# Cross-attention with a routed expert layer: another order of the head, of the turns and of the last scores

## The edit

Head: the loads of Wo, Wg, bo and the gates move from ScalarE's DMA queue to SyncE's, and behind the laying of the first batches. Wk is loaded in two halves; batch 0's keys are projected, split and laid by halves (even heads first, then odd heads, and its scores follow that order). VectorE, not GpSimd, computes the low parts of batch 0. The first query parts are laid by ScalarE's queue. The transposes of xn for batches 1 to 7 and the Q projection of batch 1 move from ahead of the first scores into stages 0 and 1.

Q's bias: from batch 2 on the rank-one f32 matmul becomes one bf16 matmul over 128 rows, of which three hold the three bf16 parts of the bias (GpSimd makes them once) and the rest are zero.

Middle stages: the heads, projections, evacuations and halves of probabilities times V get other slots, by tables; the long pieces of VectorE's work (turn, inversion, scaling, turn back, sums of the layernorm) are spread over slots with maxima between them, where they were two blocks. The turned maxima go to another PSUM bank and are read by VectorE, where it was ScalarE.

Last stages: stages 6 and 7 take two units of transposed scores in a slot, so that batch 6's attention and its product with Wo end within stage 7. The last batch's maxima are split, turned and laid in two halves of eight heads, and half of its transposed scores are done within stage 7. Routing is by batches 0 to 5, then 6, then 7 (it was 0 to 4, 5 and 6, then 7). Behind the scatter the last batch's product with Wo, its transposes, logits and places stand later among the experts' products.

```diff
-HEADS = ((0, 1), (2, 3), (), (4, 5), (6,), (7, 8), (9, 10), (11,), (12, 13), (14, 15), (), ())
-ROUTED = ((0, 5), (5, 7), (7, 8))
+HEADS = ((0, 1), (2, 3), (4, 5), (6, 7), (), (8, 9), (10,), (11, 12), (), (13, 14, 15), (), ())
+FIRST_HEADS = ((0, 1), (2, 3), (4,), (5, 6), (7,), (8, 9), (10,), (11, 12), (13, 14), (15,), (), ())
+LATE_HEADS = ((0, 1, 2), (3,), (4, 5), (6, 7), (8, 9), (), (10, 11, 12), (13, 14), (15,), (), (), ())
+K_AT, Q_AT, V_AT = ((4, 5), (0, 1)), ((4, 6), (2, 3)), ((9, 10, 11), (7, 9, 10))
+PV_AT, WO_AT, X2T_AT, LOGITS_AT, MAX_AT = (0, 6), 5, 0, 3, 11
+HI_AT, MID_AT, VE_AT, X2E_AT = ((7, 8), (2, 3)), ((9, 11), (6, 7)), ((11, 11), (9, 9)), 0
+LATE_PV_AT, LATE_TURN_AT, LATE_WO_AT, LATE_ADD_AT = (4, 8), (10, 11), 11, 11
+LAST_SPLIT_AT, LAST_MAX_AT, LAST_X2T_AT, LAST_LOGITS_AT = (3, 8), (3, 9), 3, 3
+TOP_AT, EXP_AT, PLACES_AT, GATES_AT = 3, 4, 4, 4
+REST_AT, TURN_AT, SUMS_AT, SCALE_AT, BACK_AT, ADD_AT, STAT_AT, SPLIT_AT = ((6, 7), (5, 5)), 1, 1, 2, 3, 6, (9, 11), 9
+UNIT = tuple((n,) for n in range(UNITS))
+TWO_UNITS = tuple((2 * n, 2 * n + 1) if n < HALF else () for n in range(UNITS))
+LAST = B - 1
+FIRST_OF_LAST = ((), (), (), (), (), (), (), (0,), (1,), (2, 3), (4,), (5,))
+ROUTED = ((0, 6), (6, 7), (7, 8))
 SENT = B - 1
+def heads_in(t, n):
+    return (FIRST_HEADS if t == 0 else HEADS if t + 2 < B else LATE_HEADS)[n]
+def at(table, t):
+    return table[1 if t else 0]
+def units_in(t, n):
+    return (UNIT if t + 2 < B else TWO_UNITS)[n]
...
-            sp.dma_start(wk_sb[:, :, :], wk.rearrange("c p n -> p c n")).then_inc(s_wk, 16)
+            wk_v = wk.rearrange("c p n -> p c n")
+            sp.dma_start(wk_sb[:, :, 0:128], wk_v[:, :, 0:128]).then_inc(s_wk, 16)
             load_ctx(0)
-            sp.dma_start(x_sb[:, 1:3, :], x.rearrange("b p d -> p b d")[:, 1:3, :]).then_inc(s_x12, 16)
+            sp.dma_start(wk_sb[:, :, 128:D], wk_v[:, :, 128:D]).then_inc(s_wk2, 16)
             sp.dma_start(wv_sb[:, :, :], wv.rearrange("c p n -> p c n")).then_inc(s_wv, 16)
             load_ctx(1)
+            sp.dma_start(x_sb[:, 1:3, :], x.rearrange("b p d -> p b d")[:, 1:3, :]).then_inc(s_x12, 16)
             sp.dma_start(x_sb[:, 3:B, :], x.rearrange("b p d -> p b d")[:, 3:B, :]).then_inc(s_xrest, 16)
             sp.wait_ge(s_pad, 2)
-            lay(0)
+            def lay_first_keys(m, laid):
+                for part, ready in enumerate((s_hi, s_mid, s_lo0)):
+                    sp.wait_ge(ready, 1 + 2 * m)
+                    for j in range(NPROD):
+                        if K_PART[j] == part:
+                            sp.dma_start(k6[j:128:APART, 0, m:H:2, :], parts_k[:, 0, part, m, :])\
+                              .then_inc(laid, 16)
+            lay_first_keys(0, s_laid[0])
+            sp.wait_ge(s_mid, 2)
+            lay_queries(0, 1)
+            sp.wait_ge(s_lo0, 2)
+            lay_queries(0, 2)
+            lay_first_keys(1, s_odd)
             load_ctx(2)
+            for n, g in enumerate((gx, gf)):
+                sp.dma_start(gate_sb[:, n:n + 1], g.partition_broadcast(NQ)).then_inc(s_gate, 16)
+            sp.dma_start(bo_sb[:, :], bo.partition_broadcast(NQ)).then_inc(s_bo, 16)
             sp.wait_ge(s_pad, 4)
             lay(1)
+            sp.dma_start(wo_sb[:, :, :], wo).then_inc(s_wo, 16)
+            sp.dma_start(wg_sb[:, :, :], wg.rearrange("c p e -> p c e")).then_inc(s_wg, 16)
...
-                mm = pe.matmul(at, bq_sb[:, cols], ones_row[:, :], start=False, stop=True)
+                if b < 2:
+                    mm = pe.matmul(at, bq_sb[0:1, cols], ones_row, start=False, stop=True)
+                else:
+                    mm = pe.matmul(at, bq_rows[:, cols], ones_b[:, :], start=False, stop=True)
...
-            def scores(b, h):
-                if h == 0:
+            def scores(b, i):
+                h = order_of(b)[i]
+                if i == 0:
                     pe.wait_ge(s_laid[b % RING], LAID * (b // RING + 1))
-                if 16 * b + h >= 2:
-                    pe.wait_ge(s_max, 16 * b + h - 1)
-                if h == 0 and b > 0:
-                    pe.wait_ge(s_mrows, b)
-                pe.matmul(sc[h % 2][0:NQ, 0:NK], q6[0:MAXROW, b % RING, h, :], k6[0:MAXROW, b % RING, h, :],
+                if h == 1 and b == 0:
+                    pe.wait_ge(s_odd, 16 * NPROD)
+                if 16 * b + i >= 2:
+                    pe.wait_ge(s_max, 16 * b + i - 1)
+                pe.matmul(sc[i % 2][0:NQ, 0:NK], q6[0:MAXROW, b % RING, h, :], k6[0:MAXROW, b % RING, h, :],
                           start=True, stop=True).then_inc(s_sc, 1)
             def turn_max(b):
                 pe.wait_ge(s_mp, b + 1)
-                pe.matmul(sc[0][0:2 * H, 0:NQ], mparts[:, :, :].rearrange("p j h -> p (j h)"),
+                if b >= 2:
+                    pe.wait_ge(s_x1, b - 1)
+                pe.matmul(turned_max, mparts[:, :, :].rearrange("p j h -> p (j h)"),
+                          ident_b[:, :], start=True, stop=True).then_inc(s_mT, 1)
+            def turn_last_max(part):
+                pe.wait_ge(s_mp, LAST + part + 1)
+                if part == 0:
+                    pe.wait_ge(s_ve, 2 * B)
+                pe.matmul(pj[0:H, part, 0:NQ], last_parts[:, part, :, :].rearrange("p j h -> p (j h)"),
                           ident_b[:, :], start=True, stop=True).then_inc(s_mT, 1)
...
             pe.wait_ge(s_wk, 16)
             pe.wait_ge(s_dconst, 1)
             project_k(0, 0)
-            project_k(0, 1)
+            pe.wait_ge(s_ident, 1)
+            turn_xn(0)
             pe.wait_ge(s_wq, 32)
             pe.wait_ge(s_xnTe, 1)
             project_q(0, 0)
             project_q(0, 1)
+            pe.wait_ge(s_wk2, 16)
+            project_k(0, 1)
             pe.wait_ge(s_wv, 16)
             for n in range(NCH):
                 project_v(0, n)
-            turn_xn(1)
-            pe.wait_ge(s_cones, 1)
+            pe.wait_ge(s_cones, 2)
             project_k(1, 0)
             project_k(1, 1)
-            pe.wait_ge(s_xnTe, 2)
-            project_q(1, 0)
-            project_q(1, 1)
-            for n in (2, 3, 4):
-                turn_xn(n)
             pe.wait_ge(s_ve, 2)
-            for t in range(B + 1):
-                front, attend = t < B, t >= 1
-                ahead = t + 2 < B
+            for t in range(B):
                 if t == 1:
                     pe.wait_ge(s_wo, 16)
                     pe.wait_ge(s_wg, 16)
-                if t == B:
-                    break
...
+                    if t == 0 and n == 0:
+                        turn_xn(1)
+                    if t == 0 and n == 1:
+                        pe.wait_ge(s_xnTe, 2)
+                        project_q(1, 0)
+                        project_q(1, 1)
+                    if t + 2 < B:
+                        for m in range(2):
+                            if n == at(K_AT, t)[m]:
+                                project_k(t + 2, m)
+                        if n == at(Q_AT, t)[0]:
+                            if t == 0:
+                                pe.wait_ge(s_bq, 1)
+                                turn_xn(2)
+                                turn_xn(3)
+                            if t == 1:
+                                turn_xn(4)
+                                pe.wait_ge(s_xnTe, len(XN_TURNS) - 1)
+                            if t == 5:
                                 pe.wait_ge(s_xnTe, len(XN_TURNS))
-                            project_q(t + 2, n - 3)
-                    if t + 1 < B and n in (7, 8, 9):
-                        if n == 7:
-                            pe.wait_ge(s_rest, min(2 * t + 6, 2 * B))
+                        for m in range(2):
+                            if n == at(Q_AT, t)[m]:
+                                project_q(t + 2, m)
...
+            turn_xn2(LAST - 1)
+            for u in range(HALF, UNITS):
+                scores_T(LAST, u)
+                if u == HALF:
+                    half_of_probs_v(LAST, 0)
+                if u == HALF + 1:
+                    logits(LAST - 1)
+                if u == HALF + 4:
                     places(1)
-            half_of_probs_v(B - 1, 1)
+            half_of_probs_v(LAST, 1)
...
-            act.dma_start(bq_sb[:, :], bq).then_inc(s_wq, 16)
-            for n, g in enumerate((gx, gf)):
-                act.dma_start(gate_sb[:, n:n + 1], g.partition_broadcast(NQ)).then_inc(s_gate, 16)
-            act.dma_start(bo_sb[:, :], bo.partition_broadcast(NQ)).then_inc(s_bo, 16)
-            act.dma_start(wo_sb[:, :, :], wo).then_inc(s_wo, 16)
-            act.dma_start(wg_sb[:, :, :], wg.rearrange("c p e -> p c e")).then_inc(s_wg, 16)
+            act.dma_start(bq_sb, bq[0, :].partition_broadcast(3)).then_inc(s_wq, 16)
...
+                    if 2 <= t < LAST:
+                        if n == TURN_AT:
+                            turn_heads(t - 2)
+                        if n == SUMS_AT:
+                            invert_sums(t - 2)
```

(115 more changed lines are left out.)

330 lines of the change are left out of this document (214 added, 116 removed).

## The computation

```python
# x (8, 112, 256), ctx (8, 375, 192); 16 heads of 16; 8 experts
def attention(query, ctx):                      # query = layernorm(x)
    q = query @ Wq + bq; k = ctx @ Wk + bk; v = ctx @ Wv + bv    # split in heads
    attn = softmax(q @ k.T * 16 ** -0.5)
    return (attn @ v) @ Wo + bo
def ffn(x):                                     # x = layernorm(x), 896 tokens
    probs = softmax(x @ wg); idx = argmax(probs)
    mask = one_hot(idx) * (place of the token in its expert < 112)
    gate = sum(probs * mask)
    return gate * (x @ W[idx].T + b[idx])       # 0 for a token past the capacity
x = x + tanh(g_xattn) * attention(layernorm(x), ctx)
x = x + tanh(g_ffn) * ffn(layernorm(x))
```

## Where the time went without the edit

| | before |
|---|---|
| time, median of 3 (lowest to highest) | 236.82 us (236.16 to 237.24) |
| profiled execution: its own time / its span | 239.49 us / 237.6 us |
| mean granted TensorE clock | 0.914 |
| TensorE matmuls busy | 182.1 us (77%) |
| VectorE busy | 129.5 us (55%) |
| ScalarE busy | 83.4 us (35%) |
| GpSimd busy | 71.1 us (30%) |
| chain that ended last | PE 53%, DVE 17%, DMA 10%, ACT 6%, issue 6%, POOL 4% |

### One profiled run, no edit

How to read it: one execution, slowest core, us unless ns; L and a number is a source line. 1 busy time by engine, 2 the same in 40 slices (tenths; PEclk the granted TensorE clock), 3 DMA queues, 4 the chain that set the end, 5 groups by cost and what they waited for, 6 DMA issues and landing times.

```text
span 237.6 us, 4443 instructions
## 1 busy us (share of the span) xinstructions
PE 182.1 (77%) x1727; PEld 135.0 (57%) x1727; DVE 129.5 (55%) x315; ACT 83.4 (35%) x179; POOL 71.1 (30%) x80
## 2 busy tenths in 40 slices
PE   0953976669879898998988989679467787366894
PEld 0642644447757685775776768468345676245641
DVE  6124368625656846673764684764465434506653
ACT  0440143114543662544355366326202456022100
POOL 7174267800550510330060042030006501403540
PEclk9996898879999999999999999999758779959799
DMA  6697066730017606704640840589400600274110
GB/s 194 182 197 177 0 156 174 178 98 0 3 25 184 186 3 152 213 30 103 153 140 17 196 132 1 136 246 311 129 0 12 185 23 19 65 199 139 49 53 19
DMA packets 25526, 26.60 MB, mean 112 GB/s; under 512 B 9520, under 2 KB 23723, under 8 KB 25394
## 3 DMA queue, kind: packets, MB, share of 16 engines
q1 hardware_dynamic: 23360, 23.29, 37.3%
q0 software_dynamic: 944, 2.28, 3.1%
q10 hardware_dynamic: 1202, 0.76, 1.4%
HBM read 9.26 MB, written 5.29 MB: 61 GB/s over the span
## 4 chain that ended last, share of the span: by engine, by line
PE 53%; DVE 17%; DMA 10%; ACT 6%; issue 6%; POOL 4%; SPq 2%; ACTq 0%; another core or an unknown queue 0%; DVEq 0%; POOLq 0%
PE pj L365 10%; PE pj L382 8%; PE sc L395 8%; PE sT L411 8%; DMA q<-mrows 7%; DVE nmax L788 5%; PE misc L440 3%; PE pj L575 3%; DVE rest_k L778 3%; PE pj L374 3%; PE pj L375 2%; ACT parts_k L627 2%; PE sT L581 1%; SPq L337 1%; PE pv L426 1%
## 5 line engine op out<-in xcount | busy, mean ns | idle before, releaser
L788 DVE TENSOR_REDUCE nmax<-sc 112x1 f32<-112x375 f32 x128 | 66.5, 542 | 52.5 <-PE sc L395 52.0
L667 ACT ACTIVATE prob<-sT 125x448 f32<-125x448 f32 x96 | 51.7, 543 | 82.8 <-PE sT L411 79.4
L395 PE MATMUL sc<-k,q 126*112 126x375 bf16 x128 | 42.5, 357 | 13.7 <-DVE nmax L788 12.5
L411 PEld LDWEIGHTS sT<-q,k 128*125 128x125 bf16 x384 | 35.7, 146 | 19.6 <-DMA q<-mrows 10.2
L411 PE MATMUL sT<-q,k 128*125 128x112 bf16 x384 | 39.0, 232 | 8.5 <-DMA q<-mrows 7.3
L977 POOL TENSOR_SCALAR ve<-mv 112x1 f32<-112x1 f32 (+2 forms) x11 | 2.6, 234 | 99.8 <-DVE mv L821 96.3
L395 PEld LDWEIGHTS sc<-k,q 126*112 126x112 bf16 x128 | 15.9, 134 | 24.8 <-DVE nmax L788 20.0
L365 PE MATMUL pj<-ctx_sb,wk_sb 128*128 128x375 f32 x64 | 27.1, 557 | 0.0
L426 PE MATMUL pv<-prob,v_sb 125*32 125x112 f32 x768 | 23.3, 270 | 0.0
L986 POOL TENSOR_TENSOR parts_k<-rest_k,parts_k 128x750 bf16<-128x750 f32 x8 | 12.5, 1562 | 35.0 <-ACT parts_k L627 35.0
L382 PE MATMUL pj<-wv_sb,ctx_sb 128*125 128x256 f32 x84 | 22.8, 395 | 0.0
(11 more groups left out here) (117 smaller groups left out, 216.0 us busy)
## 6 DMA issues: line engine op xcount, KB each, us to landing
k<-parts_k SPq DMA_DIRECT2D x48, 187.5 KB, 3.2
q<-parts_q SPq DMA_DIRECT2D x48, 56.0 KB, 2.7
ctx_sb<-in_ctxT SPq DMA_DIRECT2D x8, 281.2 KB, 4.0
wT_sb<-in_wT SPq DMA_DIRECT2D x8, 256.0 KB, 3.0
slots<-xin SPq DMA_DIRECT2D x1, 1799.0 KB, 8.4
xin<-slots SPq DMA_DIRECT2D x8, 112.9 KB, 2.2
be_sb<-in_be SPq DMA_DIRECT2D x1, 896.0 KB, 13.1
xin<-slots SPq DMA_DIRECT2D x8, 112.0 KB, 3.0
```

What stands on the lines that cost most here:

```text
L395: pe.matmul(sc[h % 2][0:NQ, 0:NK], q6[0:MAXROW, b % RING, h, :], k6[0:MAXROW, b % RING, h, :], start=True, stop=True).then_inc(s_sc, 1)
L411: mm = pe.matmul(st[n % 2][0:CK, j * NQ:(j + 1) * NQ], k6[:, b % RING, h, c * CK:(c + 1) * CK], q6[:, b % RING, h, :], start=True, stop=True)
L667: nc.scalar.activation(prob[0:CK, n, :], st[n % 2][0:CK, 0:4 * NQ], ACT.Exp, scale=SCALE).then_inc(s_p, 1)
L788: nc.vector.tensor_reduce(nmax[:, h:h + 1], sc[h % 2][0:NQ, 0:NK], axis=AX.X, op=ALU.max, negate=True).then_inc(s_max, 1)
```

## Expected

TensorE was taken to bound the middle stages, chains between engines the head and last stages. Gains of 7, 3, 2.5 and 5 us less 0.5 us lost gave 17 us, so 220 us, range 212 to 228.

## Measured

Change in run time: -8.3%.

The changed kernel takes 217.49 us (median of 4, 216.70 to 220.39), the one before 237.03 us (median of 4 then). The ratio is 0.917, with a 95% interval of 0.912 to 0.922: about 19.5 us less. A ratio is worked out from the single runs, slow ones left out, so it can differ by some 0.002 from the quotient of the medians. The forecast was 220 us, with a range of 212 to 228.

What follows compares the result with a forecast made beforehand.

Steps and rivals of the forecast that it cites:

- The total and its range: Whole kernel: gains less the loss behind the scatter sum to 17 us, so 220 us, range 212 to 228.
- The head: Start through stage 1: rstd waits, ScalarE's load issues and 1.01 us of transposes leave the path; 7 us gained net.
- The step up to the first scores: Start of the kernel: first scores begin near 20 us instead of 29.84 us, once K of batch 1 is projected.
- what comes back: Stages 0 and 1: moved transposes, Q projection and first-stage waits for laid rows give back about 3 us.
- Q's bias: Five or six stages: two f32 pieces of 0.47 us become bf16, saving about 0.6 us a stage, 3 us in all.
- Spreading VectorE's work and the turned maxima: Five stages: spread blocks and turned maxima off the scores' bank recover 0.5 us of TensorE idle each, 2.5 us.
- Last stages: From 170 to 204 us: batch 6 ended and half the last transposed scores inside stage 7 save 5 idle us.
- Behind the scatter: After the scatter: only the order changes; work that ran during the round trip now stands behind it, 0.5 us lost.
- The way to a slower end: Two transposed units a slot starve PE, maxima waits grow 2 us a stage, clock stays 0.67; near 239 us; slower 0.04.

## Review

### Why the prediction was right in the whole, and where its steps missed

**Main cause.** The gain of 19.5 us (237.03 to 217.49 us, ratio 0.917, interval 0.912 to 0.922) is made in the middle stages, in TensorE's time. Their period fell from 19.83 to 16.11 us, and from the maxima of batch 0 to those of batch 5 the traces differ by 17.25 us. TensorE was busy for 17.84 us of such a stage before and idle for 2.0 us. After, it is busy for all of the 16.11 us. Three parts of the change, each taken back alone, lose 2.87 us a stage (VectorE's pieces spread between the maxima), 0.92 us (Q's bias in bf16) and 0.82 us (the slots of the K and Q projections), and all three together 3.76 us: the whole of the stage's gain.

The largest of the three is VectorE's order. With only its long pieces put back in blocks (turn, inversion, scaling and turn back in one; sum with x and statistics in another; both rests in a third), the changed kernel took 231.13 us, ratio 0.977: 0.060, or 14.2 us, lost. In blocks, one maximum of a stage comes late, and TensorE, with both banks of scores full, waits 1.52 us. The stage's last maxima are split late, beside an instruction of GpSimd, and it waits another 0.79 us. These blocks cost more than the ones of before did, so this is not the order's share of the gain: TensorE waits 2.4 us a stage for VectorE in that kernel, and waited 1.2 us for it before. With all three parts taken back it waits 1.6 us. VectorE was never the busy engine (12.2 of 16.1 us after), so its share of busy time did not show this; the wait of TensorE's scores for a maximum did.

**The total and its range** held: 220 us was forecast, 212 to 228, and 217.49 us measured. But two large misses cancel in part in that sum, 6.5 us too much for the head and some 12 us too little for the middle stages, so part of its closeness is luck. Its terms gave 17 us, and the two traces differ by 22.7 us; the profiled execution of the kernel before was 2.5 us slower than the median.

**The head: 7 us were forecast, and the traces show 0.5 us.** The step up to the first scores was right: they begin at 17.99 us, not at 29.84 us, and about 20 us was forecast; in the traces of six other kernels with this head they begin at 17.86 to 21.84 us. The step that failed is what comes back, put at 3 us in stages 0 and 1. The maxima of batch 0 are laid at 47.17 us, before at 47.64 us, and in the six others at 46.92 to 49.20 us: none of them shows a gain of more than 0.7 us. Between the first scores and that mark the traces hold:

- 29.18 us after, TensorE busy 21.19 and idle 8.0, at a granted clock of 0.71;
- 17.80 us before, TensorE busy 12.37 and idle 5.4, at a granted clock of 0.90.

So 8.8 us of the 11.4 us are more time of busy TensorE and 2.6 us are more idle time. The transposes of xn and one Q projection moved in. The same V projection takes 634 ns a matmul in place of 498 ns; in middle stages at a granted clock of 1.00, that is 2.4 GHz, it takes 383 ns. A mean of 0.71 means that a good part of the stretch ran at 1.2 GHz; the clock fell from 1.00, up to 18 us, to 0.68 in the 13.5 us behind it, in which TensorE was busy for only 9.23 us. Work moved behind the first scores ran there between waits for maxima (6.7 us in all, before 3.1 us). Another trace of the same head (that of the kernel with the last product with Wo put back, an edit far behind the head) had a granted clock of 0.93 between its first scores and the mark. It took 25.08 us there, TensorE busy 16.63 and idle 8.45. So at no lower clock than before 7.3 of the 11.4 us remain, 4.3 us more busy time and 3.0 us more idle time, by the moved work and its waits; the lower clock is worth some 4 us at most.

**Stage 1 and GpSimd.** Another part of what the early stages lose is a collision of VectorE with GpSimd that the change made longer. VectorE's cast of the maxima took 3.27 us in stage 0 and 3.14 us in stage 1, beside a long piece of GpSimd each time. Before it took 1.02 and 1.12 us, as it began only about 1 us ahead of the end of the same pieces. With GpSimd's two long pieces begun only behind the maxima, the casts took 0.17 us, stage 1 fell from 17.65 to 14.82 us (that stage took 20.23 us in the trace of a kernel whose edit does not touch it) and the kernel to 214.05 us, ratio 0.900 against 0.917. The Trainium skill, page "SBUF — State Buffer", section "SBUF: two separate sides", says that VectorE shares its second pair of SBUF ports with GpSimd under an exclusive lock: where an instruction of VectorE needs that pair (one in a 2-port mode, which a cast can be), the one that starts first holds it for its whole instruction and the other is blocked. The traces agree: both casts ended within 0.05 us of GpSimd's piece, while a maximum read from PSUM beside the same piece took its usual 0.55 us. No row shows in which mode the cast ran, so the lock is the page's reason and not one that these runs prove; that GpSimd's piece was the cause, they do.

**Q's bias: 3 us were forecast, about 4.5 us measured.** The saving was put at 0.6 us a stage; by the durations that it took, two pieces of 0.47 us against two bf16 ones of 0.11 us, it would have been 0.7 us. With the f32 bias alone restored the period was 17.03 us, 0.92 us more, and the kernel took 221.98 us, ratio 0.937. The step undersized the piece, as it took durations and not the time until the next matmul starts: the next matmul starts 0.05 us behind a bf16 bias and 0.40 us behind an f32 one, and the Q pair ahead of it takes 0.43 us in place of 0.52 us.

**Spreading VectorE's work and the turned maxima: 2.5 us were forecast, and this with the order of TensorE is where most of the gain was:** from the maxima of batch 0 to those of batch 5 the traces differ by 17.25 us, some 12.5 us of it beside the bias. The step counted half a microsecond of idle time in each of five stages, though 2.2 us of idle time stood in the 20 us that it had looked at. All of it went, and TensorE's busy time fell by 1.7 us a stage too, of which the bias is 0.9 us. The other 0.8 us went with the waits: it came back in part with each of the two orders put back (0.4 us with VectorE's blocks, 0.25 us with K and Q later). The order of TensorE has its share. With K and Q projections a slot later, so that the stage's first transposed scores no longer stand behind a K projection, TensorE waited 0.6 us a stage for the DMA of the maxima again, the period was 16.93 us and the kernel took 224.41 us, ratio 0.949. With this, the blocks and the f32 bias all put back, the period was 19.87 us, as before to 0.04 us, and the kernel took 240.46 us, ratio 1.019. So these three account for the middle stages' period, though their single losses add to 4.61 us where together they are 3.76 us, so no single share of the gain is known. The other bank and reader of the turned maxima, and the slots of the heads, were not taken back by themselves; with them in place the old period still returned.

**Last stages: 5 us were forecast, and the traces show 7.2 us** from the maxima of batch 5 to the last scatter, 56.82 to 49.58 us. TensorE's busy time there hardly fell (41.30 to 40.47 us), its idle time did (15.5 to 9.1 us). In the traces of four other kernels with the same last stages the stretch is 50.10 to 51.11 us, which is still 5.7 to 6.7 us less than before. No run took the late order apart, so which part of it gained this is not shown.

**Behind the scatter: 0.5 us of loss was forecast, and the traces show 2.3 us.** The direction was right, the size was not. All six traces with the changed order take 34.55 to 35.07 us there, against 32.77 us before. The granted clock in the first 10 us was 0.50 in four of them and 0.66, as before, in two, which took 34.55 and 34.76 us. So 1.8 to 2.0 us of the loss stand at the same clock, and the lower one is worth at most 0.5 us. With the last batch's product with Wo put back ahead of the experts, where TensorE was waiting for the tokens' round trip, the stretch took 31.86 us. So the changed order and not the clock of those 10 us is the main cause. That it is the product with Wo rests on one trace: the clock behind the first 10 us was 1.00 there and 0.91 in the six, and how much of the 2.7 to 2.9 us it is stays open. The time of that kernel, 217.02 us, ratio 0.914 (0.905 to 0.922), can't be told from the changed kernel's.

**The way to a slower end** that was named, two units of transposed scores a slot starving TensorE and the clock staying at 0.67, did not come: the clock of the stretch up to the last scatter was 0.90, before 0.85.

### What to carry to other kernels

Where one engine (here TensorE) fills two buffers that another, much less busy one must empty, look at the longest run of the other's remaining work, not at its share: a block of 1.8 us in front of a maximum cost 1.5 us of TensorE in every stage of the kernel with the blocks. Count the whole idle time of the bounding engine in the repeated stage as what an order can win, 2 us of 20 here, and count every removed piece of it in full once no slack is left. A stage that starts earlier has gained nothing until the next fixed mark comes earlier: here work moved behind the first scores came back as busy time and waits, 7.3 us of it even at a granted clock of 0.93.

### What the runs showed of the hardware

A cast of 112x16 elements on VectorE, 0.17 us alone, took 3.27 and 3.14 us beside a GpSimd instruction of 4.50 and of 3.52 us, and ended within 0.05 us of it; begun with no GpSimd instruction beside it, it took 0.17 us. A maximum read from PSUM beside the same GpSimd instruction took 0.55 us, as elsewhere. The 3.52 us piece only fills a buffer that is first read some four stages later, and it cost TensorE a wait of 2.71 us.
